# A new order of the work inside each engine's step of a recommendation tower

## The edit

The quarters, tiles and operations stay; only the order of each engine's list, and for some operations the step in which they run, are different.

- TensorE: before, `turn_z, turn, project(q-1), g_product, late layers, fold, gram(q-1), last_layer`; after, `turn, g_product, project(q-1), turn_z, gram(q-2), late layers, fold, last_layer`. In steps with `m == 0`, and in step 63, the fold goes ahead of the late layers.
- VectorE: the scaling of the projection into `tt` and the reciprocal `rstd2` ahead of it are split: `rstd2` is the last thing of step `q` and `tt` the first of step `q + 1`. `fold_lo` moves from the end of a step to the next step, behind `tt`. The sum of squares (`var2`) and the copy into `gram_s` go behind the row scaling `emb_n`.
- ScalarE: the square root of `var1` goes ahead of `square`; `gram_copy` behind it; the root of `var2` directly ahead of `fold_hi`; `z_n` moves one step later, as does the copy of the output (`y_all`); `pairs_hi` moves from lag 6 to lag 7; the dense split moves from `m == 0` to `m == 2`.
- SyncE: the load of dense data is issued behind the stores and loads of the same quarter.

```diff
-LAG_PAIRS, LAG_INTERACT, LAG_TURN, LAG_HIDDEN1, LAG_HIDDEN2 = 6, 7, 8, 9, 10
-STEPS = QUARTERS - NQ + LAG_HIDDEN2 + 1
+LAG_INTERACT, LAG_TURN, LAG_HIDDEN1, LAG_HIDDEN2, LAG_OUT = 7, 8, 9, 10, 11
+STEPS = QUARTERS - NQ + LAG_OUT + 1
...
 # TensorE
             for q in range(STEPS):
-                if (i := late_tile(q, LAG_TURN)) is not None:
-                    turn_z(i)
-                if q < QUARTERS:
-                    turn(q)
-                if 1 <= q <= QUARTERS:
-                    project(q - 1)
-                if q < QUARTERS:
-                    g_product(q)
-                ... late layers ...
-                if q < QUARTERS:
-                    fold(q)
-                if 1 <= q <= QUARTERS:
-                    gram(q - 1)
+                m = q % NQ
+                if q < QUARTERS:
+                    turn(q)
+                    g_product(q)
+                if 1 <= q <= QUARTERS:
+                    project(q - 1)
+                if (i := late_tile(q, LAG_TURN)) is not None:
+                    turn_z(i)
+                if 2 <= q < QUARTERS + 2:
+                    gram(q - 2)
+                folds_first = m == 0 or q == QUARTERS - 1
+                if not folds_first:
+                    late_layers(q)
+                if q < QUARTERS:
+                    fold(q)
+                if folds_first:
+                    late_layers(q)
                 if (i := late_tile(q, LAG_HIDDEN2)) is not None:
                     last_layer(i)
...
 # VectorE, the order of one step
-  gram_s copy (q-2), z_lo, prod, x_affine, var1, x_inverse, var2 (q-1), rstd1, emb_n,
-  rstd2 (q-1), tt (q-1), dense_lo, pairs_lo, rstd3, fold_lo (q)
+  tt (q-2), fold_lo (q-1), rstd3, prod, var1, x_inverse, x_affine, pairs_lo, rstd1, emb_n,
+  z_lo, var2 (q-1), gram_s copy (q-2), dense_lo, rstd2 (q-1)
 # ScalarE, the order of one step
-  emb_t, x_root, gram_copy (q-2), z_hi, square (q-1), x_scale, std1, std2 (q-1), dense_hi,
-  pairs_hi, h2, junk_z + std3, fold_hi (q), z_n, h1, y_all
+  emb_t, x_root, y_all, z_n, pairs_hi, std1, z_hi, square (q-1), x_scale, gram_copy (q-2), h1,
+  dense_hi, h2, std2 (q-1), fold_hi (q), junk_z + std3
```

More of the change, by code:

```diff
@@ L243, in _ @@
                 i, u = divmod(q, NQ)
[L244 to L248, removed]
                 await_(sp, pairs_out, i - 1)
@@ L257, in _ @@
                                  bounce[i % 2, u, :, :, r, :].rearrange("j p x -> p j x")).then_inc(regrouped[i % 2], 16)
+                if u == 0 and i + 2 < TILES:
+                    sp.wait_ge(x_made, i + 1)
+                    sp.wait_ge(dense_split, i + 1)
+                    sp.dma_start(dense_in[i % 2][:], dense_tiles[:, :, samples(i + 2)]).then_inc(dense_got[i % 2], 16)
             sp.wait_ge(yv_out, TILES - 1)
@@ L412, in last_layer, with setup_products, late_layers @@
                 mm.then_inc(yv_done, 1)
-            for q in range(STEPS):
-                if (i := late_tile(q, LAG_TURN)) is not None:
-                    turn_z(i)
-                if q < QUARTERS:
-                    turn(q)
-                if q == 1:
-                    pe.wait_ge(s_bias, 1)
-                if 1 <= q <= QUARTERS:
-                    project(q - 1)
-                if q < QUARTERS:
-                    g_product(q)
[L425 to L437, removed]
+            def setup_products():
+                pe.wait_ge(s_mix_ready, 1)
+                pe.wait_ge(s_wl, 16)
+                for k in range(RK):
+                    mm = pe.matmul(gram_bank[1][:], mix_w[:, k, :], wl_sb[:, k, :], start=(k == 0), stop=(k == QK))
+                mm.then_inc(s_mix_ps, 1)
+                pe.wait_ge(s_w1, 16)
+                pe.wait_ge(s_pack_c, 16)
+                for m in range(KH1):
+                    for k in range(KO):
+                        mm = pe.matmul(tower_bank[:, m:m + 1], w1_sb[:, k, m * P:(m + 1) * P], bl_sb[:, k:k + 1],
+                                       start=(k == 0), stop=(k == KO - 1))
+                mm.then_inc(s_b1_ps, 1)
+            def late_layers(q):
                 if (i := late_tile(q, LAG_INTERACT)) is not None:
@@ L452, in _ @@
                     hidden2(i)
+            for q in range(STEPS):
+                m = q % NQ
[3 more added lines that the diff above has]
+                if 1 <= q <= QUARTERS:
+                    if q == 1:
+                        pe.wait_ge(s_bias, 1)
+                    project(q - 1)
+                if (i := late_tile(q, LAG_TURN)) is not None:
+                    turn_z(i)
+                if 2 <= q < QUARTERS + 2:
+                    if q == 3:
+                        pe.wait_ge(s_wl_ready, 1)
+                    gram(q - 2)
+                if q == 1:
+                    setup_products()
+                folds_first = m == 0 or q == QUARTERS - 1
+                if not folds_first:
+                    late_layers(q)
                 if q < QUARTERS:
@@ L456, in _ @@
                     fold(q)
-                if 1 <= q <= QUARTERS:
-                    if q == 2:
-                        pe.wait_ge(s_wl_ready, 1)
-                    gram(q - 1)
+                if folds_first:
+                    late_layers(q)
                 if (i := late_tile(q, LAG_HIDDEN2)) is not None:
@@ L514, in _ @@
                     x_root(i + 1)
-                if 2 <= q < QUARTERS + 2:
-                    gram_copy(q - 2)
+                if (t := late_tile(q, LAG_OUT)) is not None:
+                    act.wait_ge(yv_done, t + 1)
+                    act.activation(y_all[0:1, samples(t)].rearrange("o (g j) -> o j g", j=4),
+                                   tower_bank[0:1, H2:H2 + P].rearrange("o (j g) -> o j g", j=4),
+                                   ACT.Copy).then_inc(yv_out, 1)
+                if (t := late_tile(q, LAG_TURN)) is not None:
+                    act.wait_ge(z_rstd, t + 1)
+                    act.activation(z_n[:], tower_bank[:, 0:OU], ACT.Copy, scale=rstd3[:]).then_inc(z_scaled, 1)
+                if (t := late_tile(q, LAG_INTERACT)) is not None:
+                    act.wait_ge(regrouped[t % 2], 256 * (t // 2 + 1))
+                    await_(act, z_done, t)
+                    act.activation(pairs_hi[:], pairs[t % 2][:], ACT.Copy).then_inc(pairs_high, 1)
+                if q < QUARTERS:
+                    act.wait_ge(var1_done, q + 1)
+                    sqrt(std1[:, chunks_of(m), :], var1[:, chunks_of(m), :], 1.0, std1_done)
                 if (t := late_tile(q, LAG_TURN)) is not None:
@@ L526, in _ @@
                     x_scale(i + 1)
-                if q < QUARTERS:
[L528 to L533, removed]
+                if 2 <= q < QUARTERS + 2:
+                    gram_copy(q - 2)
+                if (t := late_tile(q, LAG_HIDDEN1)) is not None:
+                    act.wait_ge(h1_done, t + 1)
+                    for n in range(KH1):
+                        ins = act.activation(h1_t[:, n, :], tower_bank[:, n * P:(n + 1) * P], ACT.Relu,
+                                             bias=b1_sb[:, n:n + 1], scale=1.0 / UP)
+                    ins.then_inc(h1_out, 1)
+                if m == 2 and i < TILES:
                     act.wait_ge(dense_got[i % 2], 16 * (i // 2 + 1))
@@ L536, in _ @@
                                    ACT.Copy).then_inc(dense_high, 1)
[L537 to L540, removed]
                 if (t := late_tile(q, LAG_HIDDEN2)) is not None:
@@ L546, in _ @@
                     ins.then_inc(h2_out, 1)
+                if 1 <= q <= QUARTERS:
+                    act.wait_ge(var_done, q)
+                    sqrt(std2[:], var2[:], 1.0 / PR, std_done)
+                if q < QUARTERS:
+                    act.wait_ge(fold_done, q + 1)
+                    await_(act, y_done, q)
+                    act.activation(fold_hi[:], fold_bank[:], ACT.Copy).then_inc(fold_high, 1)
                 if (t := late_tile(q, LAG_INTERACT)) is not None:
@@ L551, in _ @@
                     sqrt(std3[:], var3[:], 1.0 / O, z_std, eps_z)
[L552 to L569, removed]
                 if q == 2:
@@ L683, in _ @@
                 if 2 <= q < QUARTERS + 2:
[L684 to L690, removed]
+                    ti, tm = divmod(q - 2, NQ)
+                    dve.wait_ge(rstd_done, q - 1)
+                    await_(dve, gram_done, q - 9)
+                    dve.tensor_tensor(tt[ti % 2][:, tm * QS:(tm + 1) * QS, 0:PR],
+                                      y_banks[:].rearrange("p (s q) -> p s q", q=PR),
+                                      rstd2[:].unsqueeze(2).broadcast_to([P, QS, PR]), ALU.mult).then_inc(norm_done, 1)
+                if 1 <= q <= QUARTERS:
+                    dve.wait_ge(fold_high, q)
+                    dve.tensor_tensor(fold_lo[:], fold_bank[:], fold_hi[:], ALU.subtract).then_inc(fold_out, 1)
                 if (t := late_tile(q, LAG_TURN)) is not None:
-                    dve.wait_ge(zt_out, t + 1)
```

(34 more changed lines are left out.)

## The program it belongs to

```python
# 2048 samples; e: 26 table rows of 64 numbers per sample; dense: 256 numbers per sample
x = layer_norm(dense @ Wd.T, gd, bd)                    # 128
y = layer_norm(einsum('bnd,ed->bne', e, Ws), gs, bs)    # 26 x 128, row scaling
y = einsum('bne,pn->bep', y, Wsi)                       # 128 x 32, the projection
y = layer_norm(y, gsi, bsi)                             # over the 32
T = concatenate([x[:, None, :], swapaxes(y, 1, 2)], 1)  # 33 x 128
Z = einsum('bnd,bmd->bnm', T, T)                        # pair products
out = layer_norm(Z[:, TRIL_I, TRIL_J] @ Wl.T, gl, bl)[..., :384]
h = concatenate([out, dense], 1)
h = maximum(h @ W_top1 + b_top1, 0)
h = maximum(h @ W_top2 + b_top2, 0)
y = h @ W_top3
```

## Where the time went without the edit

| what | value |
|---|---|
| median of 3 runs | 625.54 us |
| the profiled execution | 624.84 us, span 622.9 us |
| TensorE (PE) busy | 487.2 us, 78% |
| VectorE (DVE) busy | 436.9 us, 70% |
| ScalarE (ACT) busy | 291.2 us, 47% |
| GpSimd (POOL) busy | 406.3 us, 65%, with 118.3 + 7.6 us of issue between its gathers |
| mean granted TensorE clock | 0.962 |
| PE waiting in fold (L339) for `emb_n` | 85.2 us |

### Profiler output for the unedited kernel

How to read it: one execution, slowest core, us unless ns; L and a number is a source line. 1 busy time by engine, 2 the same in 40 slices (tenths; PEclk the granted TensorE clock), 3 DMA queues, 4 the chain that set the end, 5 groups by cost and what they waited for, 6 DMA issues and landing times.

```text
span 622.9 us, 18902 instructions
## 1 busy us (share of the span) xinstructions
PE 487.2 (78%) x7943; PEld 366.3 (59%) x7943; DVE 436.9 (70%) x737; ACT 291.2 (47%) x743; POOL 406.3 (65%) x420
## 2 busy tenths in 40 slices
PE   1546767878798878788787889787887878897865
PEld 0424555666666566666666666666666666666554
DVE  3586785778777777777787777777777777777720
ACT  1211633555555544555545545444555455454522
POOL 5787777777777777777777777777777777300000
PEclk9978776999999998999999999989999999999988
DMA  8112122232322222232223222222322222211100
GB/s 298 30 24 37 36 49 46 43 57 50 58 46 56 43 59 49 45 57 44 59 48 60 47 55 49 53 49 44 57 45 56 51 58 45 41 21 23 23 17 1
DMA packets 64983, 31.59 MB, mean 51 GB/s; under 512 B 45058, under 2 KB 57603, under 8 KB 64644
## 3 DMA queue, kind: packets, MB, share of 16 engines
q0 software_dynamic: 13312, 13.66, 12.6%
q1 hardware_dynamic: 51156, 13.73, 10.5%
q10 hardware_dynamic: 432, 3.01, 1.2%
HBM read 25.10 MB, written 5.25 MB: 49 GB/s over the span
## 4 chain that ended last, share of the span: by engine, by line
DVE 43%; PE 36%; issue 11%; ACT 7%; DMA 2%; SPq 0%; ACTq 0%
DVE tt L723 11%; PE gram_bank L363 8%; PE y_banks L352 6%; DVE prod L697 5%; DVE var L703 5%; PE prod_bank L328 5%; DVE var L708 5%; PE turn_bank L316 5%; DVE gram_s L687 4%; DVE emb_n L714 3%; PE tower_bank L375 3%; PE fold_bank L339 3%; DVE rstd L720 3%; DVE rstd L711 2%; ACT gram_s L504 2%
## 5 line engine op out<-in xcount | busy, mean ns | idle before, releaser
L278 POOL DMA_INDIRECT emb<-in_table,ids_sb x390 | 376.7, 966 | 118.9 <-issue 118.3
L339 PE MATMUL fold_bank<-fold_w,emb_n 128*128 128x192 f32 (+4 forms) x512 | 91.7, 324 | 85.2 <-DVE emb_n L714 85.2
L339 PEld LDWEIGHTS fold_bank<-fold_w,emb_n 128*128 128x128 f32 x512 | 80.0, 199 | 98.4 <-DVE emb_n L714 95.2
L687 DVE COPY_PREDICATED gram_s<-first_sb,gram_bank 128x128 f32<-128x128 int32 x64 | 45.4, 709 | 96.8 <-ACT gram_s L506 96.7
L471 ACT ACTIVATE std<-var,eps 128x32 f32<-128x32 f32 (+2 forms) x128 | 39.6, 309 | 114.8 <-DVE var L703 65.4
L723 DVE TENSOR_TENSOR tt<-y_banks,rstd 128x1024 f32<-128x1024 f32 x64 | 78.4, 1225 | 2.2
L708 DVE TENSOR_REDUCE var<-square 128x32 f32<-128x1024 f32 x64 | 77.2, 1207 | 0.9 <-ACT square L524 0.9
L555 ACT ACTIVATE fold_hi<-fold_bank 128x512 f16<-128x512 f32 x64 | 38.2, 597 | 78.5 <-PE fold_bank L339 77.1
L524 ACT ACTIVATE square<-y_banks 128x1024 f32<-128x1024 f32 x64 | 65.8, 1029 | 8.4 <-PE y_banks L352 8.2
L328 PEld LDWEIGHTS prod_bank<-gram_w,emb_t 128*128 128x128 f32 x416 | 52.0, 193 | 29.5 <-ACT emb_t L496 26.8
L328 PE MATMUL prod_bank<-gram_w,emb_t 128*128 128x128 f32 x416 | 64.3, 294 | 1.5 <-DVE tt L623 1.3
(11 more groups left out here) (136 smaller groups left out, 923.6 us busy)
## 6 DMA issues: line engine op xcount, KB each, us to landing
emb<-in_table,ids_sb POOLq DMA_INDIRECT x390
bounce<-gram_s SPq DMA_DIRECT2D x64, 80.0 KB
pairs<-bounce SPq DMA_DIRECT2D x256, 20.0 KB
dense_in<-in_dense_t SPq DMA_DIRECT2D x16, 128.0 KB
wl_sb<-in_wl ACTq DMA_DIRECT2D x1, 1280.0 KB, 7.0
w_sb<-in_w ACTq DMA_DIRECT2D x1, 1280.0 KB, 10.6
w_sb<-in_w SPq DMA_DIRECT2D x1, 512.0 KB, 11.2
emb<-in_table,first_sb POOLq DMA_INDIRECT x26
```

The lines of the kernel that those rows point to most:

```text
L278: pool.indirect_dma_start(emb[i % 2][:, k, h, :], None, table[:, :], bass.IndirectOffsetOnAxis(ap=at, axis=0)).then_inc(gathered[i % 2][m] ...
L339: mm = pe.matmul(fold_bank[:, c * PR:(c + width) * PR], merged(emb_n[:, k:k + 1, :, :]), fold_w[:, k, s0:s0 + width, :].rearrange("p s q - ...
L687: dve.copy_predicated(gram_s[:, u, :, :, 0:QK].rearrange("p r g k -> p g k r"), take_upper.rearrange("p (k r) -> p k r", r=4).unsqueeze(1) ...
```

## A guess before measuring

No engine full; a ring from gram through `tt` bounds the steady tile. TensorE's 28.6 us plus 4.7 us of new gaps make 33.3 us, 0.6 us less; over 15.5 tiles 9 us, so 616 us, range 597 to 636 us.

## On the chip

The edit saved 3.8% of the run time.

| | before | after |
|---|---|---|
| median | 626.02 us (4 runs, 625.07 to 627.33) | 601.81 us (4 runs, 600.42 to 604.18) |
| span of the profiled execution | 622.9 us | 599.3 us |
| mean granted TensorE clock | 0.962 | 0.980 |
| TensorE busy | 487.2 us, 78% | 478.8 us, 80% |
| TensorE waiting in fold for `emb_n` | 85.2 us | 9.6 us |

The ratio is 0.9616 (95% interval 0.9579 to 0.9653), a gain of 24.2 us between the medians.

What follows compares the result with a forecast made beforehand.

Steps and rivals of the forecast that it cites:

- the sum of the forecast: Steady tile of 28.6 + 4.7 = 33.3 us, 0.6 us less; over 15.5 tiles a gain of 9 us.
- What bounds the tile: Steady steps: no engine is full; TensorE is busy 28.58 of 33.86 us, and a ring lies behind its 5.28 us gaps.
- the fold's wait would go: TensorE, steady tile: most of the 5.28 us of gaps, mostly the fold waiting for `emb_n`, should go.
- The new waits: TensorE, each tile: 2.8 us for `emb_t` behind the turn, 1.1 us behind `junk_z`, some 0.8 us kept; 4.7 us.
- The tile: Steady tile: 33.86 us falls to about 33.3 us, 0.6 us less.
- The drain and the set-up keep their chains: Start and end of the kernel: their chains stay as they are; the gain was summed over 15.5 tiles.
- GpSimd as a cap: GpSimd's gathers: 1.25 us each, 32.5 us a tile, would cap a much larger gain.
- The rival of the prediction: VectorE's list becomes the ring: 2.6 us old plus 3.7 us new gaps, tile 34.9 us, 642 us; chance of slower 0.21.

## Afterwards

### Why the prediction had the direction and the steady tile right, and the size wrong

The change made the kernel faster by 24.2 us (626.02 to 601.81 us); 9 us had been forecast (616 us). The main cause is that the new order cuts the ring through VectorE and TensorE (pair products, turn, projection, product, row variance, scaling, `tt`), a chain in which each waits for the one before it and the last one held up the first of the next step. The batch runs as 64 quarters, four to a tile. Against the old order with its clock held up by filler matmuls the cut gives 13.9 us: 9.6 us in the 13 tiles from quarter 8 to 60 and 4.3 us between quarters 2 and 8. Two other causes come on top: 5.4 us in the set-up, where VectorE's work on the weights now begins earlier, and some 8 us of TensorE clock, which the old order's gaps had let fall. At the end 2.7 us are lost. As the two kernels were run, that is 11.8 us in the 13 tiles, 8.9 us between quarters 2 and 8, 5.8 us in the set-up, less 2.7 us.

That 601.8 us lies within the stated range of 597 to 636 us is not owed to the sum of the forecast: what made the difference, the chains of the first eight quarters and the clock, stood in none of its terms.

- **What bounds the tile, and that the fold's wait would go: right.** TensorE's wait in the fold for `emb_n` fell from 85.2 to 9.6 us. That this needs the whole order was shown by undoing parts of the changed kernel: with the pair products alone put back to the end of the step it took 730.0 us, with the sum of squares alone put back ahead of the row scaling 697.7 us (one run each), both slower than the kernel before. These two runs show that each part is needed in the new order; what each would give in the old one was not tried. In the first of them `tt` also comes later behind the scaling than in the kernel before (2.82 us against 0.99 us), so its 730 us are not a measure of the old ring.
- **The new waits: right within 0.4 us in their sum, in part by luck.** Forecast were 3.9 us a tile behind the turn and `junk_z` and 0.8 us in the step where the fold goes first, 4.7 us in all. In the tile at 300 us they are 1.64 + 0.58 + 0.86 + 0.58 = 3.66 us for `emb_t`, 0.36 us for `emb_n` and 0.33 us for `fold_lo`, 4.35 us in all. The fold's own wait came to less than half of the 0.8 us, and the wait for `fold_lo`, which was not forecast, nearly made up for it.
- **The tile: right.** Forecast were 33.3 us; from the scaling of quarter 8 to 60 a tile takes 430.87 / 13 = 33.14 us. Against 33.88 us (440.42 / 13) of the old order with its clock held up, that is 0.73 us a tile, where 0.6 us had been forecast. Over the 13 tiles the 11.8 us stand against 7.8 us forecast; 2.3 us of the rest are the clock.
- **"The drain and the set-up keep their chains": this is the step that failed, together with the clock below.** The first eight quarters were taken for tiles like the others. The rows that the sum rested on came all from one tile in the middle at full clock. Between quarters 0 and 8 the kernel gained 14.6 us.
  - In the set-up 4.0 of the 5.8 us lie between quarters 0 and 1. There VectorE begins to prepare the mixing weights at 27.26 and not at 31.10 us. In the kernel before, that move alone gave nothing that can be told from zero (ratio 0.9986, 0.9966 to 1.0005), since the projection then held up the product on TensorE; the new order has the product first. That the two moves together give the 4.0 us is read from the traces; no run tried the pair. The other 1.8 us lie between quarters 1 and 2, where `fold_lo` went into the next step, so that the 4.4 us in which VectorE finishes the mixing weights no longer wait behind it. That move alone, made in the kernel before, gave 2.5 us (ratio 0.9952, 0.9931 to 0.9973).
  - Between quarters 2 and 8 the kernel gained 8.9 us: 4.3 us by the order and the rest by the clock. Only the last of these steps has a late layer in it (`interact`), so TensorE has little to fill the ring's waits with, and cutting the ring pays 0.7 us a step, where it pays 0.18 us a step in the 13 tiles behind. The steps that end with the scaling of quarters 6 and 7 take 6.87 and 6.84 us after, 9.47 and 10.06 us before.
- **The clock: left out.** In the kernel before the granted clock was 0.78 between 60 and 119 us, with stretches at 0.50, the 1.2 GHz level; TensorE had just sat idle for 5.9 us in the fold of quarter 2, and in the steps that followed it had a gap each. At 1.2 GHz the ring's own matmuls are slower, which widens the ring: the fold took 2.50 us at 60.78 us, and the fold of the same shape 1.36 us at full clock (at 307.03 us). By stretches of 4 us (TensorE's busy time stands behind the length, the clock third from the end):

```profile
56.00:60.00 4.00, 0.00 (x0) 0.00 (x0) 3.96 (x8) 0.30 (x1) 2.88 (x4) 0.84 0.24 45
60.00:64.00 4.00, 3.22 (x63) 2.99 (x67) 2.23 (x6) 1.00 (x3) 3.09 (x4) 0.50 0.27 45
64.00:68.00 4.00, 3.33 (x51) 1.91 (x41) 3.02 (x7) 3.70 (x5) 3.08 (x4) 0.81 0.18 33
68.00:72.00 4.00, 1.36 (x8) 1.17 (x8) 3.90 (x7) 0.62 (x2) 3.08 (x4) 1.00 0.35 64
72.00:76.00 4.00, 3.89 (x85) 2.30 (x84) 3.39 (x3) 3.63 (x5) 3.39 (x3) 0.57 0.13 25
```

  TensorE does nothing from 56 to 60 us, the clock is 0.50 in the next stretch, and it goes up and down from there. Two tiles behind quarter 8 also lost 1.5 us each. Filler matmuls whose results nobody uses, put into the gaps of the old order, made it faster: 617.5 against 625.7 us (ratio 0.9874, 0.9848 to 0.9899), at a clock of 1.00 from 120 us on. The Trainium skill (TensorE: Matmul & The Clock Gate, section "What's actually happening") calls the throttled state the default, which activity releases. The filler run agrees: with matmuls added, the clock from 60 to 120 us was 0.93, where it was 0.78 up to 119 us without them. In the changed kernel the clock is 0.82 in the set-up, 0.92 from 60 us to quarter 8 and 1.00 in the tiles behind.
- **The drain took 2.7 us longer, and this was not forecast either.** From the last scaling (`emb_n` of quarter 63) to the last square there were 4.74 us before:

```profile
585.44 0.56 DVE L714 TENSOR_TENSOR emb_n<-emb,rstd 128x384 f32<-128x384 f32 x1
...
590.18 1.02 ACT L524 ACTIVATE square<-y_banks 128x1024 f32<-128x1024 f32 x1 [0.48 <-PE y_banks L352]
```

  After it is 8.15 us. The fold now goes ahead of `interact` of the tile before, so `interact` stands between the fold and the last projection. That ended at 563.9 us, but its square began only at 565.82 us on ScalarE, behind `z_hi` of the tile before, which waits for `junk_z`, `z_n` and the turn of `z`:

```profile
557.67 0.56 DVE L726 TENSOR_TENSOR emb_n<-emb,rstd 128x384 f32<-128x384 f32 x1
...
563.52 0.38 PE L352 MATMUL y_banks<-fold_lo,wg_hi 64*128 64x512 f16 x2
...
564.22 0.58 ACT L533 ACTIVATE z_n<-tower_bank,rstd 128x384 f32<-128x384 f32 x1 [0.23 <-DVE rstd L706]
...
565.43 0.49 ACT L543 ACTIVATE z_hi<-tower_bank 128x384 f16<-128x384 f32 x1 [0.64 <-PE tower_bank L382]
565.82 1.02 ACT L548 ACTIVATE square<-y_banks 128x1024 f32<-128x1024 f32 x1
```

  This is read from the trace alone; no run tried it. Nor are the 2.7 us clear of the clock: in the old order with only the finishing of the weights moved, quarter 60 to the end took 63.9 us too, and there the last `interact` took 5.13 us, where it took 3.45 us in the kernel before and 5.11 us in the changed one. From the last scaling on, the granted clock was 0.82 there, 0.91 in the kernel before and 0.92 in the changed one.
- **GpSimd as a cap: not reached, but nearer than forecast.** Its gathers were put at 32.5 us a tile. From quarter 12 to quarter 60 they took 32.67 us a tile before and 33.11 us after, where a tile takes 33.14 us. Past its start GpSimd waits 2.1 us in all for other engines in the changed kernel, and TensorE waited for no gather in the tile shown. So the gathers do not set the time yet, but a faster order of the other engines would soon run into them.
- **The rival of the prediction,** 642 us with VectorE's list as the new ring, did not come (its sum took 3.7 us for waits that the forecast itself put at 3.9 us; with these it is 645 us): VectorE's idle time sits ahead of `prod`, where it waits for TensorE (48.2 us), and TensorE has 61% of the chain that ended last.

### What to carry to other kernels

Read the first steps and the last of a software pipeline on their own, with their clock: a cut ring pays most where the filling work is not yet there, and rows from one tile in the middle say nothing of it. Where TensorE has a gap in every step, look at the granted clock ahead of everything else; matmuls into an idle bank, placed in the gaps, tell what the clock alone is worth, and here they made the kernel 1.3% faster. A new order is one thing: parts of it taken alone can be worth nothing, and parts of it left out cost 96 to 128 us here. A run that undoes one part of a new order shows that the part is needed, and not what it would give in the old one.

### What the runs showed of the hardware

A low clock lengthens the ring that lowered it. With the pair products put back, the kernel took 128 us more, where the waits alone had been put at 43 to 63 us. Of the 128.8 us between the two traces, 74.7 us are idle time of TensorE and 54.1 us are busy time: the same 7943 matmuls took 532.9 us and not 478.8 us, at a mean clock of 0.89 and not 0.98. The six product matmuls of a step took 1.65 us where they take 0.94 us at full clock:

```profile
346.33 1.65 PE L328 MATMUL prod_bank<-gram_w,emb_t 128*128 128x128 f32 x6 [0.66 <-ACT emb_t L507]
```

Added work was free where it lay in gaps: in the kernel before with filler throughout, TensorE was busy 404.66 us of the 440 from 120 us on, and a tile took the same 33.9 us that it takes without filler at full clock.
